# Causal masks of the second attention layer added in row tiles of 64, in two unequal parts

## The edit

Before, both masks of a masked unit are matmuls of all 128 rows and 512 columns with an identity as weights. After, each mask has two matmuls of 64 rows: a "whole" one of 512 columns, which writes the bank from its start (64 rows of the mask and zeros in the other 64), and one of four blocks of 64 columns, 256 in all, which adds the other triangle. The weights are a half identity, `[I 0]` or `[0 I]`. Score masks use row tile `js`, maximum masks row tile `jm`, which is the other one; they are issued in turn, after the waits of both. The half identities are built once at the start by one fill and two copies on VectorE.

```diff
--- before.py
+++ after.py
@@ -69,8 +69,11 @@
     n = np.arange(P)
     c[:, C_IDENT:C_IDENT + P] = np.eye(P)
     c[:, C_BEFORE:C_BEFORE + P] = n[:, None] < n[None, :]
-    c[:, C_MASK_QK:C_MASK_QK + P] = np.where(n[None, :] > n[:, None], MASK, 0)
-    c[:, C_MASK_KQ:C_MASK_KQ + P] = np.where(n[:, None] > n[None, :], MASK, 0)
+    row, col = n[:, None] % STRIP, n[None, :STRIP]
+    c[:, C_MASK_QK:C_MASK_QK + STRIP] = np.where(col > row, MASK, 0)
+    c[:, C_MASK_QK + STRIP:C_MASK_QK + P] = MASK
+    c[:, C_MASK_KQ:C_MASK_KQ + STRIP] = MASK
+    c[:, C_MASK_KQ + STRIP:C_MASK_KQ + P] = np.where(col < row, MASK, 0)
     c[:, C_EXP0:C_EXP0 + E0] = np.arange(E0) - E0
     c[:, C_EXP1:C_EXP1 + E1] = np.arange(E1) - E1
     c[:, C_FILL:C_FILL + FILLS] = SLOTS1 * np.arange(FILLS)
@@ -488,6 +491,20 @@
                 def rows(j, end):
                     return slice(STRIP * j, STRIP * j + end)
 
+                def mask_piece(bank, j, name, half):
+
+
+                    whole = half == (1 if name == "mask_kq" else 0)
+                    blocks, triangle = bank.rearrange("p (t n) -> p t n", t=QT), const[name][:].rearrange("p (t n) -> p t n", t=QT)
+                    to, src = slice(STRIP * half, STRIP * (half + 1)), slice(STRIP * (1 - half), STRIP * (2 - half))
+                    if whole:
+                        pe.matmul(bank, half_ident(j, half), const[name][rows(j, STRIP), :], start=True, stop=False)
+                    else:
+                        pe.matmul(blocks[:, :, to], half_ident(j, half), triangle[rows(j, STRIP), :, src], start=False, stop=False)
+
+                def half_ident(j, half):
+                    return const["ident_halves"][rows(j, STRIP), 2 * half:2 * half + 2, :].rearrange("p a n -> p (a n)")
+
                 for b, steps in batches():
                     if b == -1:
                         experts0["route_tensor"](pe)
@@ -528,14 +545,17 @@
                                 if si % (UNITS[layer] // 2) == 0:
                                     wait(pe, sems["shift_in"], n.at("shift_in"))
                                 wait(pe, sems["probs"], n.at("probs") - (RING - 1))
-                                if masked_s:
-                                    pe.matmul(sbank, ident_bf[:], const["mask_kq"][:], start=True, stop=False)
                             if mi is not None:
                                 if mi % (UNITS[max_layer] // 2) == 0:
                                     wait(pe, sems[f"strips{half}"], n.at(f"strips{half}"))
                                 wait(pe, sems["max_out"], n.at("max_out") - (RING - 1))
+                            for i in range(2):
+                                if masked_s and js == 0:
+                                    mask_piece(sbank, 0, "mask_kq", 1 - i)
                                 if masked_m:
-                                    pe.matmul(mbank, ident_bf[:], const["mask_qk"][:], start=True, stop=False)
+                                    mask_piece(mbank, jm, "mask_qk", i)
+                                if masked_s and js == 1:
+                                    mask_piece(sbank, 1, "mask_kq", 1 - i)
                             for i in range(max(len(score_pieces), len(max_pieces))):
                                 if js == 0 and i < len(score_pieces):
                                     score_piece(i)
@@ -1106,6 +1126,11 @@
                 dve.wait_ge(sems["consts"], 32)
                 for k, at in (("mask_qk", C_MASK_QK), ("mask_kq", C_MASK_KQ)):
                     dve.tensor_copy(const[k][:].rearrange("p (t n) -> p t n", t=QT), const["all"][:, at:at + P].unsqueeze(1).broadcast_to([P, QT, P]))
+                link(dve.memset(const["ident_halves"][:], 0.0))
+                for j in range(2):
+                    here = slice(STRIP * j, STRIP * (j + 1))
+                    dve.tensor_copy(const["ident_halves"][here, 0:4:3, :],
+                                    const["all"][here, C_IDENT + STRIP * j:C_IDENT + STRIP * (j + 1)].unsqueeze(1).broadcast_to([STRIP, 2, STRIP]))
                 for k, at in (("ident_bf", C_IDENT), ("before", C_BEFORE)):
                     op = dve.tensor_copy(const[k][:], const["all"][:, at:at + P])
                 op.then_inc(sems["const"], 1)
@@ -1641,7 +1666,8 @@
         const = {
             "all": every, "ident": every[:, C_IDENT:C_IDENT + P], "holt": every[:, C_HOLT:C_END],
             "minus_half": sb("minus_half", [P, 2 * QT]), "ones": sb("ones", [P, P], BF16),
-            **{k: sb(k, [P, P], BF16) for k in ("ident_bf", "before")}, **{k: sb(k, [P, S], BF16) for k in ("mask_qk", "mask_kq")},
+            **{k: sb(k, [P, P], BF16) for k in ("ident_bf", "before")}, "ident_halves": sb("ident_halves", [P, 4, STRIP], BF16),
+            **{k: sb(k, [P, S], BF16) for k in ("mask_qk", "mask_kq")},
         }
         const["onehot_bf"] = sb("onehot_bf", [P, NT * E0], BF16)
         routes = [{"at": [sb(f"at{n}{i}", [P, NT], U32) for i in range(k)], "weight": [sb(f"weight{n}{i}", [P, NT]) for i in range(k)]}
```

## The program it belongs to

```python
H, hd = 16, 8
q, k, v = (proj(Wq), proj(Wk), proj(Wv))
scores = jnp.einsum('bhqd,bhkd->bhqk', q, k) * hd ** (-0.5)
scores = scores + (-slopes[:, None, None] * jnp.where(causal, dist, 0.0))[None]
scores = jnp.where(causal[None, None], scores, -jnp.inf)
attn = jax.nn.softmax(scores, axis=-1)
out = jnp.einsum('bhqk,bhkd->bhqd', attn, v)
```

## The kernel as it stood

| | us |
|---|---|
| median of 3 runs (lowest, highest) | 1215.3 (1214.4, 1220.12) |
| the profiled execution | 1225.2 |
| its span | 1223.4 |
| TensorE matmuls busy, of the span | 1049.8 (86%) |
| VectorE busy | 777.8 (64%) |
| ScalarE busy | 655.4 (54%) |
| GpSimd busy | 542.9 (44%) |
| L532, score masks: 128 of 128x512, mean 403 ns | 51.5 |
| L538, maximum masks: 128 of 128x512, mean 394 ns | 50.4 |
| VectorE's maximum of one bank, mean | 0.68 to 0.69 |
| ScalarE's exponential of one bank, mean | 0.60 |

### One profiled run, no edit

The page is one execution under the profiler, slowest core; times in us unless marked ns, Lnnn a source line. Parts: engine busy times, 40 slices in busy tenths (PEclk is TensorE's granted clock), DMA queues, the critical chain, the costliest instruction groups (busy, mean ns, idle before and its releaser), DMA issues.

```text
span 1223.4 us, 24580 instructions
## 1 busy us (share of the span) xinstructions
PE 1049.8 (86%) x8630; PEld 545.9 (45%) x8630; DVE 777.8 (64%) x1698; ACT 655.4 (54%) x1244; POOL 542.9 (44%) x566
## 2 busy tenths in 40 slices
PE   5439989988989899998989898789959999888996
PEld 5212229833333333332334445345438897444543
DVE  7359773377878787878865556776644444567731
ACT  1100572266767676666766655446644444566664
POOL 4155310063636373646455464237850000866763
PEclk9955899999999999999999989979979999899987
DMA  6455246581514142322323241614456887434411
GB/s 170 136 137 131 71 136 175 162 251 35 121 28 119 30 102 47 78 71 64 86 54 96 44 106 29 172 46 127 120 164 195 247 253 197 126 82 112 95 39 44
DMA packets 133349, 137.61 MB, mean 112 GB/s; under 512 B 14233, under 2 KB 115193, under 8 KB 133017
## 3 DMA queue, kind: packets, MB, share of 16 engines
q1 hardware_dynamic: 127096, 123.59, 38.9%
q0 software_dynamic: 6144, 12.60, 3.9%
HBM read 88.11 MB, written 54.58 MB: 117 GB/s over the span
## 4 chain that ended last, share of the span: by engine, by line
PE 53%; POOL 17%; DVE 10%; ACT 6%; issue 6%; DMA 3%; SPq 1%; POOLq 0%; ACTq 0%; DVEq 0%
PE ps_banks L556 7%; PE ps_banks L521 6%; PE ps_banks L1466 5%; PE ps_banks L513 5%; POOL sent L1605 4%; POOL tokens L908 4%; DVE a_neg_max L758 3%; PE ps_banks L632 3%; PE ps_banks L596 3%; PE ps_banks L1479 3%; PE ps_banks L1245 2%; PE ps_banks L1259 2%; PE ps_banks L627 2%; PE ps_banks L575 2%; PE ps_banks L584 2%
## 5 line engine op out<-in xcount | busy, mean ns | idle before, releaser
L758 DVE TENSOR_REDUCE a_neg_max<-ps_banks 128x1 f32<-128x512 f32 x512 | 325.5, 684 | 89.2 <-PE ps_banks L521 86.8
L673 ACT ACTIVATE a_probs<-ps_banks 128x512 f32<-128x512 f32 x512 | 283.6, 598 | 141.6 <-PE ps_banks L513 139.4
L521 PE MATMUL ps_banks<-k_strip,q_strip 51*128 51x128 bf16 (+2 forms) x1536 | 300.2, 296 | 34.9 <-DMA k_strip<-k_rows 20.5
L513 PE MATMUL ps_banks<-q_strip,k_strip 53*128 53x128 bf16 (+3 forms) x1408 | 286.4, 301 | 22.0 <-DVE a_neg_max L758 8.5
L675 ACT ACTIVATE a_probs<-ps_banks 128x512 f32<-128x512 f32 x256 | 147.5, 596 | 117.5 <-PE ps_banks L513 113.4
L521 PEld LDWEIGHTS ps_banks<-k_strip,q_strip 51*128 51x128 bf16 x1536 | 101.6, 96 | 224.8 <-ACT a_probs L673 113.0
L908 POOL DMA_INDIRECT tokens<-made,at x96 | 93.1, 970 | 154.5 <-DMA made<-work 126.9
L513 PEld LDWEIGHTS ps_banks<-q_strip,k_strip 53*128 53x128 bf16 x1408 | 95.4, 96 | 129.6 <-ACT a_probs L673 54.3
L556 PE MATMUL ps_banks<-a_probs,v_aug 128*32 128x512 f32 x1024 | 139.6, 618 | 0.0
L760 DVE TENSOR_REDUCE a_neg_block<-ps_banks 128x4 f32<-128x512 f32 x128 | 86.9, 689 | 62.3 <-PE ps_banks L521 61.9
L763 DVE TENSOR_REDUCE a_neg_block<-ps_banks 128x4 f32<-128x512 f32 x128 | 83.5, 684 | 35.3 <-PE ps_banks L521 34.9
(11 more groups left out here) (225 smaller groups left out, 1719.6 us busy)
## 6 DMA issues: line engine op xcount, KB each, us to landing
work<-in_pack SPq DMA_DIRECT2D x40, 450.0 KB, 3.5
q_rows<-a_q_parts SPq DMA_DIRECT2D x96, 128.0 KB
k_rows<-a_k_parts SPq DMA_DIRECT2D x96, 128.0 KB
q_strip<-q_rows SPq DMA_DIRECT2D x64, 192.0 KB
k_strip<-k_rows SPq DMA_DIRECT2D x64, 192.0 KB
work<-in_w SPq DMA_DIRECT2D x32, 256.0 KB, 3.2
sent<-in_zeros SPq DMA_DIRECT2D x14, 512.0 KB, 7.5
work<-sent SPq DMA_DIRECT2D x56, 128.0 KB, 3.2
```

Of the source, the lines that this page charges most:

```text
L513: mm = pe.matmul(sbank[:, at:at + hi - lo], k_now[rows(js, ROW_END), slot, kt * P:(kt + 1) * P], q_now[rows(js, ROW_END), slot, lo:hi], st ...
L521: mm = pe.matmul(mbank[:, at:at + hi - lo], q_next[rows(jm, ROW_SHIFT), slot, qt * P:(qt + 1) * P], k_next[rows(jm, ROW_SHIFT), slot, lo:h ...
L673: act.activation(probs[si // 4 % 2][:, si % 4, :], bank, ACT.Exp).then_inc(sems["probs"], 1)
L758: dve.tensor_reduce(neg_max[:, half, qt, hd:hd + 1], bank, AX.X, ALU.max, negate=True).then_inc(sems["max_out"], 1)
```

## Forecast, written ahead of the run

The prediction took TensorE to bound the kernel where the change acts: 1215 us, less 6 us before the sends and 9 us after the experts, plus 1 us setup, gives about 1201 us, range 1188 to 1211 us.

## Measured

About level: a run takes 0.46% less time than it did.

The median went from 1218.0 us to 1213.2 us, 20 runs each. The ratio is 0.9954 (95% interval 0.9938 to 0.9971): 4.8 us by the medians, 5.6 us by the ratio, faster by 0.46%. One of the 20 runs after took 3897 us at a granted clock of 1.0; it is left out of the ratio, whose other runs all lie between 1207.1 and 1219.2 us. The forecast was 1201 us, with 1188 to 1211 us as the range; that is a gain of 14 us from a base of 1215.3 us, the median of the first three runs, where the median of all 20 is 1218.0 us.

A forecast was written before the change was run, and what follows sets the result against it.

The forecast's parts named there:

- the forecast's own shares: Saving kept per stretch: perhaps half of 12 us before 829 us, nothing during sends, a little over half of 17 us behind experts.
- That the two masks would overlap in the two row tiles: In a masked unit on TensorE, the masks overlap as the small matmuls do and take 0.32 us.
- The strongest case for the other side: 64-row matmuls with 512 columns do not overlap; masks need 0.64 us, kernel about 1222 us; slower by over 0.5%: chance 0.04.
- That a masked unit would shrink from 0.87 to 0.54 us: TensorE's masked unit: 0.32 us masks plus 0.22 us small matmuls, no tile-size change left inside; 0.33 us saved.
- That nothing would be saved while GpSimd sends the tokens: 27 units between 829 and 909 us follow GpSimd's 64 indirect sends; TensorE only waits longer for tokens, 0 us saved.
- That half would arrive before the sends, 6 us: 37 units before 829 us: waits on VectorE's routing and on ScalarE keep perhaps half of 12 us, 6 us saved.
- That a little over half would arrive behind the experts, 9 us: 52 units after the experts: VectorE's reductions, exponentials and gathers let a little over half of 17 us pass, 9 us.
- The setup, about 1 us on VectorE: Setup work for the change adds about 1 us on VectorE.

## Looking back

### Why the prediction was wrong

The change takes 0.22 us off each of 112 masked units, 25 us of TensorE's work, and the kernel gets about 5 us faster (1218.0 to 1213.2 us, ratio 0.9954). The largest cause that an experiment shows for the 20 us that do not arrive: GpSimd's indirect transfers, not TensorE, set the pace over much of the second layer. With three quarters of the second layer's sends and gathers left out, the same change brings 11.7 us (1187.1 to 1175.4 us), 7 us more. A second cause is the granted clock, about 4 us by an estimate (below).

The forecast had expected much of this loss, and still a gain of 14 us. Two steps fill the 9 us between 14 and 5 us: the size of the masked unit, about 5 us by the forecast's own shares, and the clock, about 4 us by the estimate.

**That the two masks would overlap in the two row tiles: right.** In the trace after, both masks of 512 columns start at 746.68 us and both of 256 columns 0.22 us later. The strongest case for the other side, no overlap and 1222 us, did not come.

**That a masked unit would shrink from 0.87 to 0.54 us: mis-sized, and the step that failed.** It shrank to 0.65 us, 0.22 us saved instead of 0.33 us. The forecast took 0.32 us for the masks, which is right, and 0.22 us for the small matmuls, which is their streaming alone: it left out the change of tile size when the unit ends. The last small matmul starts at 747.19 us and needs 0.05 us, and the full-array step behind it starts at 747.33 us, so about 0.1 us goes there. The change removes only the changeover inside the unit; the one at its end was in the 0.87 us and still is in the 0.65 us. The Trainium skill (TensorEngine Tiling (Array Packing), Key Properties) says that a change of tiling mode drains TensorE; the trace agrees: before the change, the small matmuls start 0.31 us behind the second full-array mask (1121.58 and 1121.89 us in the trace before), where the next full-array mask starts 0.22 to 0.23 us behind the first. With 0.22 us in place of 0.33 us, the forecast's own shares (half of 37 units, a little over half of 52, nothing of the rest, less 1 us of setup) give 4 + 6 - 1 = 9 us instead of 14 us. (The forecast also counted 116 units with both masks, where there are 112.)

**That nothing would be saved while GpSimd sends the tokens: right within 2 us.** The 64 sends take 99.9 us from first to last before, 98.0 us after, and still 96.8 us when both masks are left out there, with TensorE's busy time in the stretch down from 85.22 to 67.01 us and its wait for the tokens up from 13.3 to 24.9 us.

**That half would arrive before the sends, 6 us: the share is borne out, the size was too large with the unit's.** From the first mask to the first send the traces show 180.4 and 176.8 us, 3.6 us, at a granted clock of 0.95 in both. Half of 37 x 0.22 us is 4 us.

**That a little over half would arrive behind the experts, 9 us: not contradicted, once the unit has its size.** A little over half of 52 x 0.22 us is 6 us. The traces show 191 and 183 us for this stretch, 8 us, but at granted clocks of 0.91 and 0.93; if that difference costs its full worth, about 4 of the 8 us are the clock (an estimate). One trace each does not fix the share. That the gathers gate there is shown by leaving out all masks behind the experts: it takes at least 15 us from TensorE and brings 4 us (ratios 0.9954 to 0.9921). In the chain of that part the gathers on GpSimd rise from 12.3% before to 18.4% after and 29.1% without masks, ScalarE's wait for GpSimd's work on the gathered rows from 8.8 to 12.7 to 23.9 us, and TensorE's wait for the late exponentials from 7.0 to 10.5 to 21.4 us. Work taken from TensorE turns into that wait, and the next saving passes less than the last.

**The granted clock was not in the forecast: a term put at nothing.** Over repeated runs its mean falls from 0.945 before to 0.939 after, and to 0.922 with all masks of the second layer left out. Within the kernel after, 0.001 of clock goes with 0.7 us, so 0.006 is about 4 us. This is an estimate from how runs of one kernel differ, not an experiment, and high if the slow time lies where TensorE waits anyway. The clock falls behind pauses of TensorE: while it waits for the experts' tokens, 13.3 us before, the granted clock goes from 1.00 to 0.50, that is from 2.4 to 1.2 GHz, and it comes back after the experts have begun. That pause is 17.9 us after the change and 24.9 us without masks in the stretch ahead of it. With few transfers the fall is smaller, 0.958 to 0.955, which is about 2 of the 7 us by which the change gains more there.

**The setup, about 1 us on VectorE: right.** The fill and the two copies take 0.17, 0.22 and 0.23 us.

**What stays open.** Even with a quarter of the transfers 11.7 of 25 us arrive. For the other 13 us the traces offer candidates (the page of the kernel after has 10.1 us of TensorE waiting for VectorE's reductions in front of the score masks; the remaining 32 transfers; the clock), but no run tells them apart. No run holds the clock fixed. How much of the 0.22 us is overlap and how much the missing changeover is read from the trace alone.

### What to carry to other kernels

Before you price a saving on the busiest engine, ask in each stretch how long the next engine's fixed chain is: 64 transfers at 98 us from first to last leave TensorE almost nothing to win there, although it was busy 81% of that time before (85.22 of 105 us). When matmuls move to another tile size, count the changeovers at both ends of the group as well as inside it; one of about 0.1 us remained here, in front of full-array work. Compare the granted clock of two kernels over repeated runs: here the two profiles had 0.935 and 0.947, and the runs 0.945 and 0.939, the other way round. If a saving on TensorE vanishes, leave out the suspected gate in the old and in the new kernel alike: the change of the difference, here from 5 to 12 us, is evidence that no single trace gives; look at the clock of the runs before all of it is put down to the gate.

### What the runs showed of the hardware that was not expected

A matmul of one row tile overtakes an earlier one of the other. With the masks issued in the order "score mask 512, score mask 256, maximum mask 512, maximum mask 256" the starts were 747.61, 747.84, 747.62 and 747.84 us, and the kernel took 1211.9 us, ratio 0.9954, the same as with the masks issued in turn. The Trainium skill (TensorE: Matmul & The Clock Gate, Part 3, The mechanism) says that matmuls are strictly first in, first out in start and end; the starts in this trace differ, and the measurement decides. The Trainium skill (TensorE: Matmul & The Clock Gate, Part 3: Packing small matmuls — row/col tiling) also says that matmuls in different tiles of the array run at the same time; the trace agrees: the two masks of 512 columns start within 0.01 us.

GpSimd's indirect transfers cost the kernel far more than their place in its page suggests. Leaving out 48 sends and 48 gathers, each 0.96 us busy and 0.30 us of issue, took 32 us off the end (1219.1 to 1187.1 us), six times what the change to the masks brought. With them gone the mean granted clock rose from 0.944 to 0.958, which is part of the 32 us.

The clock goes with the spread between runs of one kernel: of the kernel after, one run took 1207.1 us at a mean granted clock of 0.947, another 1219.2 us at 0.933, and its 19 runs lie close to a line of 0.7 us for 0.001 of clock. The clock also falls with the work taken from TensorE, 0.945, 0.939 and 0.922 in the means of the kernels before, after and without masks in the second layer. So a saving on TensorE in a kernel whose pace others share can give part of itself back.
